# A selective-scan block on eight cores: ScalarE's weighted state copies in four pieces of 256 columns, one behind each decay

## The diff under test

Each weighted copy of 512 columns becomes two of 256, and each counts once in `hc_ready`, so that TensorE's waits count two per copy. The two halves of token tile 0 of step `s-1` stand behind decays 2 and 3 of step `s`, where the two whole copies stood. The two halves of token tile 1 stand one step later: those of step `s-2` behind decays 0 and 1 of step `s`.

```diff
 def turn_h(step):
-                        pe.wait_ge(s["hc_ready"], MT * (step - 1) + tt + 1)
+                        pe.wait_ge(s["hc_ready"], 2 * (MT * (step - 1) + tt + 1))
 def accumulate(step):
-                    pe.wait_ge(s["hc_ready"], MT * step + tt + 1)
+                    pe.wait_ge(s["hc_ready"], 2 * (MT * step + tt + 1))
-            def weigh_state(step, tt):
-                n = step % N
-                act.wait_ge(s["h_turned"], MT * step + tt + 1)
-                if step >= WS:
-                    act.wait_ge(s["acc_done"], MT * (step - WS) + tt + 1)
-                act.activation(weighed(step, tt), ps[4 + tt][:], ACT.Copy, scale=ccm[:, tt, N + n:N + n + 1]).then_inc(s["hc_ready"], 1)
+            def weigh_state(step, tt, part):
+                n, cols = step % N, slice(part * TM, (part + 1) * TM)
+                if part == 0:
+                    act.wait_ge(s["h_turned"], MT * step + tt + 1)
+                    if step >= WS:
+                        act.wait_ge(s["acc_done"], MT * (step - WS) + tt + 1)
+                act.activation(weighed(step, tt)[:, cols], ps[4 + tt][:, cols], ACT.Copy, scale=ccm[:, tt, N + n:N + n + 1]).then_inc(s["hc_ready"], 1)
 for step in range(STEPS):
                 decay(step, 0)
+                if 1 < step <= ON_DVE * N + 1:
+                    weigh_state(step - 2, 1, 0)
...
                 for kt in dt_units(step - 2):
                     take_dt(kt)
                 decay(step, 1)
+                if 1 < step <= ON_DVE * N + 1:
+                    weigh_state(step - 2, 1, 1)
...
                 decay(step, 2)
                 if 0 < step <= ON_DVE * N:
-                    weigh_state(step - 1, 0)
+                    weigh_state(step - 1, 0, 0)
                 decay(step, 3)
                 if 0 < step <= ON_DVE * N:
-                    weigh_state(step - 1, 1)
+                    weigh_state(step - 1, 0, 1)
```

## The computation

```python
def _selective_scan(x, dt, A, Bm, Cm):
    ...
    def step(h, inp):
        x_t, dt_t, B_t, C_t = inp
        dA = jnp.exp(dt_t[..., None] * A)                      # the decay
        dBx = dt_t[..., None] * B_t[:, None, :] * x_t[..., None]
        h = dA * h + dBx                                       # the state, 16 numbers per channel
        y = jnp.einsum('bdn,bn->bd', h, C_t)                   # states weighted by C, summed over n
        return (h, y)
...
mod = (_silu(L0_c) @ L0_wmod)
x = x + ga * mamba(layernorm(x) * (1 + ca) + sa)               # input projection, convolution, scan, gate, output projection
x = x + gb * ffn(layernorm(x) * (1 + cb) + sb)                 # stream mixing with 50 Sinkhorn turns
```

## Baseline

| what | value |
|---|---|
| median of 3 executions | 646.67 us (641.98 to 677.7) |
| the profiled execution: time, span of the slowest core | 645.09 us, 643.3 us |
| spans of the 8 cores | 636.8 to 643.3 us |
| busy over the span: VectorE, TensorE, GpSimd, ScalarE | 82%, 72%, 59%, 52% |
| 256 scans (L988) | 294.8 us, mean 1207 ns |
| 256 decays (L730) | 175.9 us, mean 690 ns |
| 96 weighted copies of 512 columns (L711) | 64.7 us, mean 674 ns |
| 128 products on GpSimd, two tiles each (L848) | 303.5 us, mean 2399 ns |

### Profiler output for the unedited kernel

How to read it: one execution, slowest core, us unless ns; L and a number is a source line. 1 busy time by engine, 2 the same in 40 slices (tenths; PEclk the granted TensorE clock), 3 DMA queues, 4 the chain that set the end, 5 groups by cost and what they waited for, 6 DMA issues and landing times. The chain is left out here.

```text
span 643.3 us, 6443 instructions; the slowest of 8 cores (636.8 to 643.3 us)
## 1 busy us (share of the span) xinstructions
PE 462.9 (72%) x1864; PEld 291.1 (45%) x1864; DVE 526.2 (82%) x1158; ACT 331.9 (52%) x539; POOL 381.0 (59%) x169
## 2 busy tenths in 40 slices
PE   2599899999699789789784787774678779350004
PEld 0376677776566556456342443333433434340003
DVE  4797654424899799599994999999999979799997
ACT  2322322236688878958889578884444421240002
POOL 0637333103989779479987598998778800097000
PEclk9999899999799999889998789997699999575557
DMA  8998322105354435322877067767143310000001
GB/s 222 322 341 241 117 88 93 39 1 151 84 128 106 92 65 112 79 69 73 194 200 207 31 162 200 195 217 193 33 135 143 114 66 0 1 2 1 1 1 65
DMA packets 25254, 73.73 MB, mean 115 GB/s; under 512 B 4019, under 2 KB 4403, under 8 KB 24132
## 3 DMA queue, kind: packets, MB, share of 16 engines
q1 hardware_dynamic: 25220, 73.33, 40.6%
HBM read 72.24 MB, written 1.08 MB: 114 GB/s over the span
## 5 line engine op out<-in xcount | busy, mean ns | idle before, releaser
L848 POOL TENSOR_TENSOR vy<-u_sb,bbc 128x1024 f32<-128x1024 f32 x128 | 303.5, 2399 | 95.5 <-DVE hring L988 50.7
L988 DVE TENSOR_TENSOR_SCAN hring<-bank_pair,vy 128x512 f32<-128x512 f32 x256 | 294.8, 1207 | 33.6 <-issue 19.2
L730 ACT ACTIVATE bank_pair<-dt_sb,alog 128x512 f32<-128x512 f32 x256 | 175.9, 690 | 89.9 <-DVE hring L988 88.8
L467 PE MATMUL bank<-idn,hring 128*128 128x128 f32 x512 | 76.5, 297 | 69.0 <-DVE hring L988 69.0
L467 PEld LDWEIGHTS bank<-idn,hring 128*128 128x128 f32 x512 | 61.5, 151 | 111.8 <-DVE hring L988 108.4
L374 PE MATMUL bank<-hT_part,w_parts 128*128 128x512 f32 x384 | 99.4, 414 | 4.8 <-POOL hT_part L830 4.3
L481 PE MATMUL bank<-tmp,idn 128*128 128x512 f32 x192 | 98.7, 640 | 3.4 <-DVE zth L1007 3.4
L374 PEld LDWEIGHTS bank<-hT_part,w_parts 128*128 128x128 f32 x384 | 73.2, 193 | 28.5 <-POOL hT_part L830 6.3
L823 POOL TENSOR_TENSOR w_parts<-wring,w_parts 128x1024 fp32r<-128x1024 f32 x16 | 38.6, 2418 | 53.7 <-DVE w_parts L918 33.5
L711 ACT ACTIVATE tmp<-bank,ccm 128x512 f32<-128x512 f32 x96 | 64.7, 674 | 0.0
L545 PE MATMUL bank<-wring,z_sb 128*128 128x512 f32 x128 | 58.3, 602 | 1.7 <-DVE z_sb L1027 1.7
(11 more groups left out here) (150 smaller groups left out, 506.5 us busy)
## 6 DMA issues: line engine op xcount, KB each, us to landing
wring<-in_w_in SPq DMA_DIRECT2D x32, 512.0 KB, 4.7
bbc<-b_rows SPq DMA_DIRECT2D x64, 256.0 KB, 6.9
wring<-in_w_mod SPq DMA_DIRECT2D x32, 512.0 KB, 6.2
dt_sb<-in_w_mod_cols SPq DMA_DIRECT2D x8, 1024.0 KB, 14.2
wring<-in_w_out SPq DMA_DIRECT2D x16, 512.0 KB, 3.7
vy<-in_x SPq DMA_DIRECT2D x4, 512.0 KB, 7.9
u_sb<-in_x SPq DMA_DIRECT2D x1, 1024.0 KB, 13.2
out_y<-dt_sb SPq DMA_DIRECT2D x2, 512.0 KB, 3.0
```

The source lines that it names most:

```text
L467: mm = pe.transpose(ps[4 + tt][:, j * P:(j + 1) * P], hring[:, (GK * step + j) % HR, M0 + tt * P:M0 + (tt + 1) * P], idn[:])
L730: act.activation(ps[6 + i % 2][:], dt_sb[:, kt, :], ACT.Exp, scale=alog[:, kt, n:n + 1]).then_inc(s["da_ready"], 1)
L848: pool.tensor_tensor(vy[:, i % VR:i % VR + 2], u_sb[:, kt % UR:kt % UR + 2], b, ALU.mult).then_inc(s["v_ready"], 1)
L988: dve.tensor_tensor_scan(hring[:, i % HR], ps[6 + i % 2][:], vslot(i), 0.0, ALU.mult, ALU.add).then_inc(s["scan_done"], 1)
```

## On the chip

Run time went up by 3.3%.

The changed kernel takes 667.89 us (median of 4 executions, 661.27 to 694.98), the kernel before 645.91 us (4 executions). The ratio is 1.033, with a 95% interval of 1.019 to 1.046; it compares undisturbed executions only, which the 694.98 is not. The profiled execution of after took 661.27 us, its eight cores 652.7 to 659.4 us (before: 636.8 to 643.3). It was the fastest of the changed kernel's executions; what lies between it and the median, 6.6 us, is in no trace.

A forecast was written before the change was run, and what follows sets the result against it. The prediction took the scans on VectorE to bind the kernel between 225 and 445 us. It added 14 us lost in steps 1 to 24 and subtracted 2 us won later: 646 + 14 - 2 = 658 us, range 649 to 668.

The forecast's parts named there:

- The main cause: Steps 1 to 24: tile 1's bank, held longer, stalls TensorE between halves of `turn_h`, delaying z projection, decay 2 and scans.
- The size of one delay: Steps 1 to 24: tile 1's bank free near 247.95, its transposes ending near 248.5 instead of 247.31; 1.2 us per pair.
- The number of pairs: Steps 1 to 24: the delay was counted over 11 to 12 pairs of steps, 13 to 14 us in all.
- The step that failed: From step 25 on: TensorE has enough room, and up to 2 us are won.
- The other side: TensorE's idle time absorbs its stall and shorter copies remove the scans' 6.5 us of waits: about 640 us; no separate chance.
- the outcome held likeliest: Whole kernel: time within 2% of before, chance 0.50, against 0.44 slower and 0.06 faster by over 2%.
- The first term: Steps 1 to 24: 14 us lost, from 1.2 us per pair of steps over 11 to 12 pairs.
- the second: From step 25 on: up to 2 us won, subtracted in the forecast sum.

## Afterwards

### Why the prediction was right, and where its sizes were off

**The main cause, foreseen and shown.** The change lets the last quarter of the weighted copy of token tile 1 stand behind decay 1 of the next step, in even steps behind the taking of the time-step product too. TensorE works in order and may not write that tile's PSUM bank before, so it stands between the two halves of its transposes; in steps 1 to 24, where z projections fill it, everything behind comes later, up to the scans. The trace shows the wait (1.17 us, ended by the weighted copy) and the pair of steps going from 9.84 to 11.23 us. With nothing split and only token tile 1's whole copy moved behind decay 1 of the next step, a pair took 11.43 us and the kernel 682.47 us, 1.04 of before; with the four pieces kept but tile 1's last piece one place earlier, ahead of the taking of the time-step product, 9.84 us and 1.008 of before; with the z projections cut to an eighth in both kernels, the wait stayed and its cost in steps 0 to 26 fell from 11.7 us to 0.8, or to 1.8 without one pair that was long in the kernel before.

**The size of one delay.** The prediction added up when tile 1's bank comes free, and when its transposes end, to 1.2 us per pair (its terms as given make 1.13); it is 1.39 (11.23 - 9.84). Two terms were small. The 256-column piece was sized by another 256-column copy (`copy_z`, 0.38 us) and takes 0.47; and four transposes by themselves take 0.66 us, not half of the 1.09 us that eight take in one piece.

**The number of pairs.** It counted 11 to 12 pairs, 13 to 14 us in all. The median over the cores is 11.7 us, and the cores lie between 159.7 and 164.2 us where before took 149.3 to 150.7. Fewer pairs lose than it counted: on the three cores that took 159.7 us seven pairs lose 1.2 to 1.4 us each, which is 9.4 of their 9.8 us over before's median. Others lose nothing: steps 10 to 12, with the softplus of the next group, take 18.7 us after and 18.8 before. So a price that was too low met a count that was too high.

**A term that it did not have: TensorE's clock.** Nine pairs take 12.9 us, 1.7 more than the 11.23 of the others, and in each of them the granted clock falls. They are on the five of the eight cores that took over 161 us, and the metric is the slowest core. Here are such a pair and a plain one on core 4 of after, as stretches: busy time of TensorE, its weight loads, VectorE, ScalarE, GpSimd, then the granted clock, DMA share and GB/s. The first stretch is `accumulate` of the plain pair, the second the wait in the transposes of the other pair, the third what follows the wait.

```profile
242.50:244.60 2.10, 2.08 (x8) 1.26 (x9) 2.10 (x3) 2.07 (x5) 1.74 (x2) 1.00 0.00 0
251.90:253.70 1.80, 0.68 (x5) 0.42 (x4) 1.36 (x2) 1.67 (x4) 1.78 (x1) 1.00 0.50 182
253.70:257.60 3.90, 3.85 (x8) 2.11 (x9) 3.90 (x4) 3.87 (x8) 3.54 (x3) 0.56 0.00 0
```

```profile
254.61 3.20 PE L481 MATMUL bank<-tmp,idn 128*128 128x512 f32 x4
```

After the wait, in which TensorE was busy 0.68 of 1.80 us, the clock stood near its lower level (0.56 over the stretch, 1.2 GHz for most of it), and the four products of `accumulate` took 3.20 us instead of 1.88. In the kernel before, the same pairs (those from steps 4, 6, 8, 14, 16 and 24) took 9.84 to 9.87 us on all eight cores. Why the clock falls behind some of these waits and not behind others, no run here tells.

**The step that failed.** From step 25 on the prediction expected TensorE to have room and up to 2 us to be won from ScalarE's shorter copies. Steps 26 to 48 lost time instead: 4.4 us by the medians of the starts, 3.1 us core by core. 1.8 us of it is one step: step 34, with the last softplus, takes 13.49 us instead of 11.68, 13.34 with nothing split and only the late place, and 12.05 with the four pieces and the earlier release. So that is the late place again, at a long hold-up of ScalarE.

The rest isn't settled. Part of it lies where ScalarE also takes two modulation results, in step 40 for one. This is the stretch from its first decay to that of the next step on core 7 of both kernels, before and then after (columns as above):

```profile
384.01:388.55 4.54, 2.81 (x12) 1.51 (x12) 4.54 (x5) 4.54 (x9) 4.54 (x3) 1.00 0.98 287
```

```profile
398.39:403.36 4.97, 3.20 (x13) 1.49 (x12) 4.67 (x5) 4.96 (x10) 4.97 (x3) 1.00 0.96 333
```

ScalarE has no pause in either, and with four pieces in place of two copies it needs 0.43 us more; steps 40 to 42 grow by as much, from 8.97 to 9.42 us in the median. That speaks for a part of the splitting. In the Trainium skill, page "Perfetto Trace Analysis", section "Optimizing Scalar/DVE Operations", each ScalarE instruction has a data-access overhead, and grouping work can improve throughput if the engine is saturated. This trace agrees that there is an overhead, with 463 ns for half the columns of a 674 ns copy. But that the splitting costs time in steps 26 to 48 is not shown: with nothing split and only the late place, steps 40 to 42 took 9.34 us too, and steps 26 to 48 took 121.3 and 124.1 us on the two cores that can be compared, with the four pieces and the earlier release 120.9 and 120.3, with the change 120.7 to 123.5, in the kernel before 116.4 to 119.8. Both of these part versions lose here, and no run has the pieces at the old places, which would show what the splitting alone costs.

**The other side.** The prediction's rival was that TensorE's idle time would take up the stall and the scans' 6.5 us of waits would be won, for 640 us. It did not come: between 225 and 445 us the scans' idle time rose from 20.5 to 28.7 us on the slowest cores, and their waits for decays from 2.3 us to 4.9 or more on every core.

**Luck in the total.** 667.89 us lies 0.1 us below the upper end of the range of 649 to 668, and the outcome held likeliest, within 2% of before, is not what the ratio of 1.033 points to. The first term, 14 us, met 11.7 with a price too low, a count too high and no term for the clock; the second, 2 us won, was a loss; and 6.6 us of the measured median lie in executions without a trace.

### What to carry to other kernels

Ask of a copy that empties a PSUM bank not how long it takes but when the bank's next writer gets there, and behind what the copy stands in its engine's order; a piece moved behind one more instruction can hold another engine that does its own work in order. Price such a wait only where that engine has no room: the same 1.17 us cost 1.4 us per pair of steps with whole z projections and 0.1 to 0.7 us with projections cut to an eighth. When a copy is split to smooth one engine, the last piece's end is what counts, and here moving that one piece ahead of two instructions gave most of the loss back (1.008 of before instead of 1.033).

### What the runs showed of the hardware

In two runs, the one with nothing split and only tile 1's copy at the late place and the one with the four pieces and tile 1's last piece one place earlier, six cores had a granted clock of 0.81 through most of steps 0 to 26, between the two levels, and two cores had not. Here is the second of them over 180 to 220 us (columns as in the stretches above), core 0 and then core 2:

```profile
180.00:220.00 40.00, 40.00 (x143) 25.45 (x142) 31.03 (x28) 30.76 (x62) 31.29 (x14) 0.81 0.38 90
```

```profile
180.00:220.00 40.00, 36.91 (x149) 23.31 (x147) 33.64 (x30) 36.48 (x68) 34.06 (x16) 0.96 0.33 106
```

On core 0 TensorE is busy all of the 40 us, and a pair takes 11.93 us instead of 9.84: where TensorE has no room, its clock sets the pair as surely as a wait does. Beside these two, on the same chip, the kernel before took 656.83 us: its cores with a mean clock of 0.85 to 0.86 took 647 to 657 us and those with 0.88 to 0.90 took 634 to 643. In the runs beside the change it took 645.91 us. The Trainium skill, page "TensorE: Matmul & The Clock Gate", section "Seeing it yourself", knows a current limiter that takes a whole die to 13/16 of the clock; the 0.81 agrees, but here core 2 had 0.96 over these 40 us, and 1.00 over the first 30 of them, while core 0 of the same die stood at 0.81.
